# Four stacked graph layers: each softmax multiplied by its inverse sums in two operations on GpSimd, with transpositions that wait half by half

## What was changed

`normalise` issues one product per row half, each with an increment of the semaphore, so the semaphore counts halves; all thresholds on it are scaled by `T = 2`. The transpositions of softmaxes (`turn_1`, `turn_2`, `turn_3`) wait for the first half ahead of the first two blocks and for the second half ahead of the last two. The transpositions of `x1`, `x2` and `x3` keep one wait.

```diff
             def normalise(probs, inv, ready, done):
+
                 wait(pool, ready)
-                nc.gpsimd.tensor_tensor(probs, probs, spread(inv), ALU.mult).then_inc(done, 1)
+                for t in range(T):
+                    nc.gpsimd.tensor_tensor(probs[:, t], probs[:, t], inv[:, t:t + 1].broadcast_to([P, N]), ALU.mult)\
+                        .then_inc(done, 1)
...
             def inverse_1(b, h):
-                inverse((exp1_done, b * H + h + 1), (probs1_ready, b * H + h - 1), inv1[:, h % 2], sum1[:, h % 2], inv1_ready)
+                inverse((exp1_done, b * H + h + 1), (probs1_ready, T * (b * H + h - 1)), inv1[:, h % 2], sum1[:, h % 2], inv1_ready)
...
-            def transposes(b, tile, src, ready):
+            def transposes(b, tile, src, ready, halves=False):
                 if b == 0:
                     pe.wait_ge(loaded_adj, 16 * N_ADJ)
-                wait(pe, ready)
+
+
                 wait(pe, banks.vacant(tile, b))
+                if not halves:
+                    wait(pe, ready)
                 for t in range(2):
+                    if halves:
+                        pe.wait_ge(ready[0], ready[1] + t + 1)
                     for k in range(2):
                         ins = nc.tensor.transpose(banks.half(tile)[:, k, rows_cut(t)], src[:, t, rows_cut(k)], ident[:])
                 ins.then_inc(banks.filled(tile, b)[0], 1)
...
             def turn_1(b, h):
-                transposes(b, f"t1_{h}", p1[:, h % 2], (probs1_ready, b * H + h + 1))
+                transposes(b, f"t1_{h}", p1[:, h % 2], (probs1_ready, T * (b * H + h)), halves=True)
 
             def turn_2(b):
-                transposes(b, "t2_", p2, (probs2_ready, b + 1))
+                transposes(b, "t2_", p2, (probs2_ready, T * b), halves=True)
 
             def turn_3(b, h):
-                transposes(b, f"t3_{h}", p3[:, h % R3], (probs3_ready, b * HM + h + 1))
+                transposes(b, f"t3_{h}", p3[:, h % R3], (probs3_ready, T * (b * HM + h)), halves=True)
```

More of the change, by code:

```diff
@@ L925, in inverse_1 @@
             def inverse_1(b, h):
-                inverse((exp1_done, b * H + h + 1), (probs1_ready, b * H + h - 1), inv1[:, h % 2], sum1[:, h % 2], inv1_ready)
+                inverse((exp1_done, b * H + h + 1), (probs1_ready, T * (b * H + h - 1)), inv1[:, h % 2], sum1[:, h % 2], inv1_ready)
             def inverse_2(b):
-                inverse((exp2_done, b + 1), (probs2_ready, b), inv2[:], sum2[:], inv2_ready)
+                inverse((exp2_done, b + 1), (probs2_ready, T * b), inv2[:], sum2[:], inv2_ready)
             def inverse_3(b, h):
-                inverse((exp3_done, b * HM + h + 1), (probs3_ready, b * HM + h - 2), inv3[:, h % R3], sum3[:, h % R3], inv3_ready)
+                inverse((exp3_done, b * HM + h + 1), (probs3_ready, T * (b * HM + h - 2)), inv3[:, h % R3], sum3[:, h % R3], inv3_ready)
             def elu(b, tile, expd, exp_ready, dst):
```

## The program it belongs to

```python
def softmax_attention(e, adj, values):      # e: logits, masked where adj is 0
    return jax.nn.softmax(masked(e, adj), axis=-1) @ values

x = layernorm(x + gat_ffn(x, adj))          # 4 heads of 256, then one output head, ELU, FFN, layer norm
x = layernorm(x + mean_like(x, adj, W1))    # deg * (x @ Wi.T + b) + adj @ (x @ Wj.T)
x = layernorm(x + attention(x, adj))        # 8 heads of 32, adj as mask, output projection
x = layernorm(x + mean_like(x, adj, W3))
```

## Baseline

| what | value |
|---|---|
| time, median of 3 runs | 1722.65 us (1719.54 to 1723.21) |
| profiled execution: time, span | 1715.24 us, 1713.3 us |
| TensorE busy | 1642.0 us, 96% |
| TensorE weight loads busy | 1443.3 us, 84% |
| VectorE busy | 1332.8 us, 78% |
| ScalarE busy | 1373.1 us, 80% |
| GpSimd busy | 1004.6 us, 59% |
| mean granted TensorE clock | 0.987 of full speed |

### Its profile

The page is one execution under the profiler, slowest core; times in us unless marked ns, Lnnn a source line. Parts: engine busy times, 40 slices in busy tenths (PEclk is TensorE's granted clock), DMA queues, the critical chain, the costliest instruction groups (busy, mean ns, idle before and its releaser), DMA issues.

```text
span 1713.3 us, 37727 instructions
## 1 busy us (share of the span) xinstructions
PE 1642.0 (96%) x13184; PEld 1443.3 (84%) x13184; DVE 1332.8 (78%) x4502; ACT 1373.1 (80%) x3755; POOL 1004.6 (59%) x937
## 2 busy tenths in 40 slices
PE   6789999999999999999999999999999999999985
PEld 5678898888889888889888888988888888888864
DVE  4467888877888887878888788888777888878774
ACT  4568888888888888888888888888888888888753
POOL 1356666555666555666655566665566665556643
PEclk9899999999999999999999999999999999999998
DMA  6000000000000000000000000000000000000000
GB/s 214 7 7 14 14 20 20 20 14 14 20 14 20 20 20 13 14 14 20 20 20 14 14 20 14 20 20 20 14 14 17 16 20 20 20 8 19 8 13 13
DMA packets 34348, 35.91 MB, mean 21 GB/s; under 512 B 2416, under 2 KB 33520, under 8 KB 34160
## 3 DMA queue, kind: packets, MB, share of 16 engines
q1 hardware_dynamic: 32416, 31.93, 6.1%
q10 hardware_dynamic: 1744, 1.58, 0.3%
HBM read 25.12 MB, written 8.39 MB: 20 GB/s over the span
## 4 chain that ended last, share of the span: by engine, by line
PE 79%; ACT 11%; DVE 5%; issue 3%; POOL 2%; DMA 1%; ACTq 0%; POOLq 0%; DVEq 0%
PE bank L1199 47%; PE bank L1216 12%; PE bank L1340 3%; PE bank L1321 3%; PE bank L1403 3%; PE bank L1376 3%; PE bank L1309 3%; DVE x L958 3%; ACT p L561 2%; ACT pt L602 2%; ACT g_key L543 2%; PE bank L1323 2%; ACT p L557 1%; ACT g_query L544 1%; ACT var_eps L509 1%
## 5 line engine op out<-in xcount | busy, mean ns | idle before, releaser
L375 POOL TENSOR_TENSOR p<-p,inv 128x512 f32<-128x512 f32 x416 | 444.2, 1068 | 358.1 <-DVE inv L923 356.0
L561 ACT ACTIVATE p<-p,nmax 128x256 f32<-128x256 f32 x832 | 414.0, 501 | 64.0 <-DVE nmax L889 56.0
L1216 PE MATMUL bank<-ident_s,p 128*128 128x128 f32 x1664 | 251.7, 278 | 8.9 <-POOL p L375 5.4
L1216 PEld LDWEIGHTS bank<-ident_s,p 128*128 128x128 f32 x1664 | 194.7, 142 | 41.5 <-POOL p L375 22.4
L889 DVE CUSTOM_DVE_ANT_0 p<-bank,att_mask 128x256 f32<-128x256 f32 x512 | 191.8, 416 | 21.5 <-PE bank L1216 14.7
L958 DVE TENSOR_SCALAR x<-x,mean_var,rstd 128x256 f32<-128x256 f32 x320 | 186.0, 623 | 28.8 <-POOL rstd L390 26.9
L390 POOL TENSOR_TENSOR rstd<-var_eps,minus_half 128x2 f32<-128x2 f32 x160 | 112.3, 702 | 153.5 <-ACT var_eps L509 153.5
L409 POOL TENSOR_TENSOR heads_l<-elu,heads_h 128x512 fp32r<-128x512 f32 x128 | 167.7, 1311 | 17.9 <-ACT heads_h L620 12.8
L889 DVE CUSTOM_DVE_ANT_0 p<-bank,gat_mask 128x256 f32<-128x256 f32 x320 | 122.4, 419 | 68.8 <-PE bank L1242 37.8
L1199 PE MATMUL bank<-pt_h,feats_h 128*128 128x256 f32 x512 | 153.1, 299 | 5.4 <-DVE pt_l L871 5.4
L561 ACT ACTIVATION_READ_ACCUMULATOR p<-p,nmax 128x1 f32 x832 | 158.2, 190 | 0.0
(11 more groups left out here) (167 smaller groups left out, 5300.1 us busy)
## 6 DMA issues: line engine op xcount, KB each, us to landing
xt_l_given<-in_xt_dram SPq DMA_DIRECT2D x32, 256.0 KB, 2.7
x_s<-in_x_dram SPq DMA_DIRECT2D x32, 256.0 KB, 2.7
out_dram<-x SPq DMA_DIRECT2D x32, 256.0 KB, 2.2
wout_l_given<-in_w_out_dram SPq DMA_DIRECT2D x2, 512.0 KB, 8.7
l_l_given<-in_l_wt_dram SPq DMA_DIRECT2D x4, 256.0 KB, 8.2
rows<-in_row_vectors_dram SPq DMA_DIRECT2D x1, 640.0 KB, 9.1
wh_l_given<-in_w_heads_dram ACTq DMA_DIRECT2D x2, 256.0 KB, 4.6
wh_l_given<-in_w_heads_dram SPq DMA_DIRECT2D x2, 256.0 KB, 4.2
```

The costliest lines, as they stand in the source:

```text
L375: nc.gpsimd.tensor_tensor(probs, probs, spread(inv), ALU.mult).then_inc(done, 1)
L561: last = nc.scalar.activation(probs[:, t], probs[:, t], ACT.Exp, bias=nmax[:, t:t + 1], scale=scale, accum_out=sums[:, t:t + 1])
L1216: ins = nc.tensor.transpose(banks.half(tile)[:, k, rows_cut(t)], src[:, t, rows_cut(k)], ident[:])
```

## Forecast, written ahead of the run

The prediction took TensorE to bound the kernel, with 79% of the chain of waits. A gain of 1.5 us and a loss of 1.5 us summed to about 0: 1722.5 us, range 1714 to 1733 us.

## On the chip

Faster: a run takes 0.83% less time than it did.

The changed kernel takes 1704.84 us (median, 1702.79 to 1707.48) where the kernel before takes 1721.1 us in the same comparison; the ratio is 0.9917, with a 95% interval of 0.9894 to 0.994. That is faster by 0.8%, outside the predicted range and on the side that was held to be less likely. The quotient of the two medians alone, 0.9906, lies inside that interval. The profiled execution took 1705.16 us, with a span of 1703.0 us.

A forecast was written before the change was run, and what follows sets the result against it.

The forecast's parts named there:

- the side that was held to be less likely: Whole kernel: faster by over 0.2%, chance 0.27, against 0.43 for within 0.2% and 0.30 for slower.
- In the middle the chain passes from one TensorE group to the next, and what can be won is bounded by TensorE's waits for the product, 4.5 us at best.: TensorE, mid-run: weight loads wait 22.4 us for products in 37 places; 37 x 0.12 = 4.5 us can be won at best.
- Transpositions that start earlier give 4.5 us at best, of which 1.5 us count.: TensorE's softmax transpositions: the first two (0.22 us) move ahead, less 0.1 us for the later product end; 1.5 us counted.
- A half takes 584 ns, a pair 0.1 us more than a whole, and GpSimd gets 42 us more work.: GpSimd's 416 products: about 0.1 us of each operation is fixed; most of the 42 us costs nothing beside 358 us idle.
- VectorE's waits for the inverse root grow by 3.6 us at worst.: VectorE waits for an operation queued behind GpSimd's products: 36 x 0.1 = 3.6 us lost at worst, 1.5 us counted.
- The added wait may hold up TensorE between the transpositions; this was the way to slower.: TensorE's issue between transpositions: 0.3 us an iteration on the chain over 32 batches, 10 us, giving 1732 us; slower had 0.30.

## Afterwards

### Why the prediction of no change was wrong

**The main cause, which the prediction did not have.** In each iteration the norm of the second layer ends with two scale-and-shifts on VectorE, and TensorE waits to transpose their result. GpSimd starts the product of the output head 0.11 us after the first of them. The second then stands still until the product has ended: the pair takes 1.45 us where it takes 0.73 us with no product beside it, and ends 0.14 us after the product. With the product in two halves it waits for the first half only, and the pair takes 1.03 us. TensorE's weight loads wait 0.27 us there in place of 0.69 us, its gap of 0.25 us closes (it is busy for 1000.00 of 1000 us in the middle of the run, where it was for 994.97), and the mean iteration takes 50.05 us in place of 50.43 us. Over 31 iterations that is 12 us of the 14 us by which 0.9917 falls short of 1; the rest is within the interval. With only this product split, 32 of 416, the ratio to the kernel before was 0.9933 (0.9907 to 0.9959); with all split but this one it was 0.9994 (0.9977 to 1.0011). With every product whole and the norms in a form that also writes an accumulator, whose pair took 1.00 us, it was 0.9882 (0.984 to 0.9923); the norms' values are others in that form.

The Trainium skill, page "SBUF — State Buffer", section "Who interferes with whom", says that a `tensor_scalar` on VectorE, except in the form that also writes out its accumulator, can take the port pair that it shares with GpSimd when its operands meet certain conditions. By the same section, whichever issues first has the pair for its whole instruction while the other is blocked. The traces agree: the product, issued while the first scale-and-shift had 0.30 us to run, is longer by 0.16 us; the second ends 0.14 us behind the product; and in the accumulating form neither is held up. No run here shows the ports themselves.

**In the middle the chain passes from one TensorE group to the next, and what can be won is bounded by TensorE's waits for the product, 4.5 us at best.** This step failed, and with it the forecast of no change: the gain came through TensorE's wait for a norm, at 0.38 us an iteration, 12 us in all. The passing of the chain was read from the stretch near 892 us. The same iteration has another stretch, in the kernel before, where the chain leaves TensorE for 8 us:

```profile
861.05 0.23 PE bank L1299 x2
...
866.54 1.10 ACT p L561 x4
867.64 0.02 issue
867.66 0.05 DVE inv L923
867.71 0.04 issue
867.75 0.14 DVE nmax L894
867.88 1.38 DVE x L958 x2
869.27 0.04 issue
869.31 0.33 PE bank L1216
```

ScalarE held 11% and VectorE 5% of the chain, and that is where it was. After the change they held 2% each. TensorE's weight loads waited 29.5 us for norms, in 34 places, which the prediction did not price, and 22.4 us for products, which it did. Its matmuls waited 16.7 us for norms, in 35 places, partly at the same moments; after the change that was 9.1 us in 6 places.

**Transpositions that start earlier give 4.5 us at best, of which 1.5 us count.** Next to nothing of it was seen. With the products split but one wait for both halves, the ratio was 0.9939 (0.9918 to 0.996), against 0.9917 (0.9894 to 0.994) with the early start, and the mean iteration took 50.07 us against 50.05 us. TensorE's weight loads waited 22.4 us for products before and 14.0 us after, but they waited as little, 13.4 us, without the early start. In the 100 us from 850 us on they waited 0.8 us in all three kernels, so the fall lies at the start and the end of the run (from 1500 us on 9.0 us before and 2.7 us after), and its reason is open.

**A half takes 584 ns, a pair 0.1 us more than a whole, and GpSimd gets 42 us more work.** A half took 629 ns in the mean and an undisturbed pair 1.18 us against 1.04 us, so 0.14 us more; GpSimd was busy 60 us longer. The extra work was put too small by a third. That it costs nothing was right: in the kernel with every product split but the head's, GpSimd had nearly all of the extra work and the ratio was 0.9994. A fill of one column (99 ns) lies below the fixed share of a product as this pair shows it, 0.14 us.

**VectorE's waits for the inverse root grow by 3.6 us at worst.** They grew from 26.9 us in 36 places to 30.6 us in 66. The total is near the forecast by luck: the waits did not grow by 0.1 us each (near 880 us one shrank from 0.65 to 0.54 us), but new short ones came. In the 100 us from 850 us on, the sum was 1.4 us both before, in two places, and after, in four. TensorE has no gap in the middle of the run after, so none of it shows in the time.

**The added wait may hold up TensorE between the transpositions; this was the way to slower.** It did not: TensorE has no gap in the middle of the run after.

### What to carry to other kernels

Before pricing a change to an operation on one engine, look at what another engine does beside it: an operation whose mean lies well above its median (623 against 410 ns here) may be held up by something, and the moment at which it ends can tell by what. Here the stall on VectorE lasted as long as the operation in flight on GpSimd, so the split of one operation out of thirteen in a batch gave the whole gain. Not every stall counts: another norm's pair went from 1.44 to 1.01 us and the time stayed. Read the chain of waits over a whole iteration, not over the stretch where the change seems to lie.

### What the runs showed of the hardware

A scale-and-shift of 128x256 on VectorE with its input and output in SBUF stood still beside a GpSimd product, 1.45 us for a pair in place of 0.73 us, and GpSimd's product was longer too, 1.20 us in place of 1.04 us. The same operation with an accumulator took 0.53 us each (at most 542 ns) and was not held up, and the product took 1.04 us; over all 416 products the mean fell from 1068 to 1043 ns. An operation of this kind on one column ran through beside a whole product, in 0.27 us.

Splitting did not always help. In another norm of the changed kernel (`norm_0`) the pair still took 1.45 us beside a product in halves:

```profile
881.50 1.45 DVE L961 TENSOR_SCALAR x<-x,mean_var,rstd 128x256 f32<-128x256 f32 x2
881.56 1.23 POOL L377 TENSOR_TENSOR p<-p,inv 128x256 f32<-128x256 f32 x2
```

There the product was issued 0.06 us into the first scale-and-shift, not 0.11 us, and the second waited for both halves (it ends at 882.95, they at 882.79). What decides which of them comes in between was not tried.
